# First layer's shared expert: its product groups two by two at four beats of a run

## What was changed

`SLOTS`, the beats of a run at which a group stands, goes from eight to four; at each of the four, two groups stand one behind the other: `up(j)` and `down(j - 1)`, or the last `down` of a sequence and the first `up` of the next. The first slot used, beat 10 of run 4, holds one group. Runs 16 and 17 keep one group at a slot, and run 17 gets a sixth slot. `made` is emptied first in, first out. In even runs the scatter of the rows goes from beat 16 to 20, the output of the shared expert from 6 to 11, the totals from 8 and 10 to 13 and 14, and their store from 15 to 18.

```diff
-SLOTS = (1, 5, 9, 13, 17, 21, 24, 27)
-SLOTS_LATE = {UNITS: (1, 5, 9, 11, 13, 15, 17, 19, 21, 23, 25, 27, 29), UNITS + 1: (2, 6, 9, 12, 14)}
+SLOTS = (3, 10, 17, 24)
+SLOTS_LATE = {UNITS: (1, 5, 9, 11, 13, 15, 17, 19, 21, 23, 25, 27, 29), UNITS + 1: (2, 6, 9, 12, 14, 17)}
...
                     while made:
-                        st.halve(*made.pop())
+                        st.halve(*made.pop(0))
                     slots = SLOTS_LATE.get(u, SLOTS)
-                    if k in slots and u >= 4 and (u > 4 or k >= SLOTS[2]) and groups:
-                        group(*groups.pop(0))
+                    if k in slots and (u > 4 or u == 4 and k >= SLOTS[1]):
+                        for g in groups[0:1 if u >= UNITS or (u, k) == (4, SLOTS[1]) else 2]:
+                            group(*g)
+                            groups.pop(0)
...
-                            if k == 16:
+                            if k == 20:
                                 st.scatter(n - 2)
                         if 0 <= n - 3 < B - 2:
-                            if k == 6:
+                            if k == 11:
                                 st.output(n - 3)
-                            if k in (8, 10):
-                                st.total(n - 3, k // 10, use())
-                            if k == 15:
+                            if k in (13, 14):
+                                st.total(n - 3, k - 13, use())
+                            if k == 18:
                                 st.store_total(n - 3)
```

## The computation

```python
x = _layernorm(x + _L0_attn_ref(x, ...))
...
    routing_output = expert_out.sum(axis=0)
    shared = jax.nn.relu(xf @ sw1 + sb1) @ sw2 + sb2
    return (routing_output + shared).reshape(B, S, D)
...
x = _layernorm(x + _L0_ffn_ref(x, ...))
x = _layernorm(x + _L1_attn_ref(x, ...))
x = _layernorm(x + _L1_ffn_ref(x, ...))
```

## The kernel as it stood

| | before |
|---|---|
| median of 3 executions | 2007.56 us (2003.97 to 2016.42) |
| the profiled execution's own time | 2002.42 us |
| its span in the profile | 2000.7 us |
| mean granted TensorE clock | 0.931 |
| TensorE matmul busy | 1793.0 us (90%) |
| VectorE busy | 1171.9 us (59%) |
| ScalarE busy | 814.1 us (41%) |
| GpSimd busy | 849.1 us (42%) |

### One profiled run, no edit

One profiled execution on the slowest core, in us unless ns is written; L12 is line 12 of the kernel. 1 busy time (PEld: TensorE's weight loads), 2 busy tenths in 40 slices (PEclk: granted clock), 3 DMA queues, 4 the chain that ended last, 5 costly groups with the idle time before them and its releaser, 6 DMA issues.

```text
span 2000.7 us, 27884 instructions
## 1 busy us (share of the span) xinstructions
PE 1793.0 (90%) x9472; PEld 1213.6 (61%) x9472; DVE 1171.9 (59%) x3557; ACT 814.1 (41%) x1567; POOL 849.1 (42%) x873
## 2 busy tenths in 40 slices
PE   5798999999989898698988887999999999999987
PEld 3465555555555555577766665666666666666665
DVE  4546555555655551345565566667676767576765
ACT  2324444444444444365544442333333333333422
POOL 1002343435253434444544635454545465444432
PEclk7658989898999999899998998999999999999999
DMA  8525252534343401254552434424334343423223
GB/s 165 97 32 81 74 98 70 94 73 90 72 86 68 104 12 43 90 163 153 135 143 67 112 91 125 106 84 109 95 94 116 91 109 84 111 60 106 85 69 100
DMA packets 121759, 187.81 MB, mean 94 GB/s; under 512 B 16404, under 2 KB 74900, under 8 KB 121620
## 3 DMA queue, kind: packets, MB, share of 16 engines
q1 hardware_dynamic: 116532, 172.68, 35.0%
q0 software_dynamic: 4608, 12.59, 1.9%
q10 hardware_dynamic: 480, 0.79, 0.3%
HBM read 112.07 MB, written 31.98 MB: 72 GB/s over the span
## 4 chain that ended last, share of the span: by engine, by line
PE 30%; DVE 10%; POOL 7%; ACT 4%; issue 4%; DMA 2%; SPq 1%; ACTq 0%; POOLq 0%; DVEq 0%
PE l_ps L64 15%; PE l_ps L2701 4%; PE l_ps L2531 3%; PE l_ps L2576 2%; PE l_ps L2590 2%; POOL l_h_hl L1981 1%; POOL l_rot L1911 1%; DVE l_hidden L2282 1%; PE l_ps L2565 1%; DMA s_pieces<-in_f_w_dram 1%; DVE l_z L2031 1%; PE l_ps L2685 1%; POOL l_probs L1937 1%; POOL l_probs L1942 1%; DVE l_ps L2073 1%
## 5 line engine op out<-in xcount | busy, mean ns | idle before, releaser
L64 PE MATMUL l_ps<-l_fxt,l_f_w 128*128 128x512 f32 x1584 | 432.1, 410 | 10.6 <-DVE l_f_w L2001 4.8
L64 PEld LDWEIGHTS l_ps<-l_fxt,l_f_w 128*128 128x128 f32 x1584 | 295.2, 193 | 87.3 <-issue 12.9
L762 DVE CUSTOM_DVE_ANT_0 l_ps<-l_ps,l_causal 128x128 f32<-128x128 f32 (+3 forms) x512 | 240.4, 514 | 150.5 <-PE l_ps L999 142.6
L1981 POOL TENSOR_TENSOR l_h_hl<-l_hidden,l_h_hl 128x512 fp32r<-128x512 f32 x96 | 132.0, 1376 | 257.8 <-ACT l_h_hl L2441 257.7
L2073 DVE CUSTOM_DVE_ANT_0 l_ps<-l_ps,l_band 128x192 f32<-128x192 f32 (+1 forms) x512 | 164.1, 362 | 90.7 <-PE l_ps L2576 89.9
L999 PE MATMUL l_ps<-l_k_st,l_q_st 48*128 48x128 f32 (+3 forms) x512 | 174.8, 426 | 23.7 <-issue 13.8
L1012 PE MATMUL l_ps<-l_q_st,l_k_st 50*128 50x128 f32 (+3 forms) x512 | 175.7, 408 | 12.4 <-DVE l_ft L818 6.4
L2381 ACT ACTIVATE l_probs<-l_ps 128x320 f32<-128x320 f32 (+1 forms) x256 | 117.2, 458 | 130.6 <-PE l_ps L2565 68.7
L999 PEld LDWEIGHTS l_ps<-l_k_st,l_q_st 48*128 48x128 f32 x512 | 91.0, 216 | 117.5 <-issue 94.1
L2701 PE MATMUL l_ps<-l_h_hl,l_f_w 128*128 128x512 f32 x576 | 153.1, 401 | 6.0 <-POOL l_h_hl L1981 6.0
L2576 PE MATMUL l_ps<-l_k_st,l_q_st 48*128 48x192 f32 (+1 forms) x512 | 130.3, 307 | 28.2 <-ACT l_probs L2381 11.8
(11 more groups left out here) (245 smaller groups left out, 3379.9 us busy)
## 6 DMA issues: line engine op xcount, KB each, us to landing
l_f_w<-gu_scratch SPq DMA_DIRECT2D x68, 512.0 KB, 3.3
s_pieces<-in_f_w_dram SPq DMA_DIRECT2D x72, 256.0 KB, 4.1
l_f_w<-down_scratch SPq DMA_DIRECT2D x68, 256.0 KB, 3.2
l_q_st<-l_qk SPq DMA_DIRECT2D x96, 128.0 KB, 4.6
l_q_st<-l_rot_hl SPq DMA_DIRECT2D x96, 128.0 KB, 4.5
l_k_st<-l_qk SPq DMA_DIRECT2D x90, 128.0 KB, 6.6
gu_scratch<-l_o_hl SPq DMA_DIRECT2D x12, 512.0 KB, 2.9
s_rows<-in_f_tiles_dram SPq DMA_DIRECT2D x12, 384.0 KB, 3.4
```

What stands on the lines that cost most here:

```text
L64: ins = pe.matmul(out, w[:, i, k, wcols], x[:, j, k, xcols], start=(n == 0), stop=(n == 3 * blocks - 1))
L762: ins = dve.tensor_tensor_reduce(out=tile, in0=tile, in1=causal[:, S - wide:S], scale=1.0, scalar=-3.0e38, op0=ALU.add, op1=ALU.max, accum ...
L1981: pool.tensor_tensor(h_hl[:, r, 1], hidden[:, r], raw(h_hl[:, r, 0]), ALU.subtract).then_inc(h_lo, 1)
```

## Measured

Run time went up by 2.3%.

The changed kernel took 2049.84 us (median of 4, 2044.52 to 2054.69) against 2008.14 us for the kernel before (the three executions of the table and one more): a ratio of 1.0228, 95% interval 1.0178 to 1.0277. It is 2.3% slower, and the whole interval lies above 1. The profiled execution of after took 2046.46 us, span 2044.7 us. Its mean granted TensorE clock is 0.908, where it was 0.931.

What follows compares the result with a forecast made beforehand. TensorE was taken to set the time where the groups stand (u = 4 to 15). Pairing's -5 to 0 us, waits' +3 to +5 us and unsized helps gave about -1 us: 2006 us, no change, range 1994 to 2021 us.

Steps and rivals of the forecast that it cites:

- No seam shows that pairing could close: Where groups stand, a group's following scores and weights start with no gap; saving at most 0.1 us a pair, up to 5.
- Six bare beats: Behind each pair, six beats without a group make TensorE wait more often for VectorE's row maxima: +3 to +5 us.
- the two rows that the prediction counted: TensorE's waits for row maxima in 230 to 700 us: 4.4 us before `up`, 3.7 us before scores, 8.1 together.
- the halved products are never waited for: Halved products are used seven beats later and never waited for; counted as a help, with no size given.
- The sum: Whole kernel: -5 to 0 and +3 to +5 us were summed to about -1 us.
- The moved stages: More even placing of totals and output was to work toward faster; no size given.
- The other side, 2026 us: Bare beats run at VectorE's pace, each pair costs 0.4 us net, 18 in all; slower by over 1% got 0.13.

## Looking back

### Why the prediction was wrong

The prediction was 2006 us, no change, from 1994 to 2021 us; the kernel took 2049.84 us. It added up a saving by pairing, a cost of waits and a small help by the moved stages, and took without saying so that every product keeps its length. That unsaid term, the clock, is the step that failed: it was put at nothing and cost some 54 us. (A group is six 128x128 by 128x512 products of the shared expert; a pair is two groups in a row; a beat is one tile of scores and one of transposed scores, the "weights"; a bare beat is one without a group.)

**The main cause, which the sum did not have.** With two groups at each of four beats, six to eight beats lie between one pair and the next, in place of two or three. TensorE works there mostly on narrow products (48 or 50 rows, or 32 columns), and where it also has to wait in such a stretch, the clock that is granted to it falls from 2.4 to 1.2 GHz. In the changed kernel it did so just as a pair began at 466.9 us, behind 6.8 us of such work with 1.6 us of waits for VectorE in it; that pair took 4.53 us where the one before it, at full clock, took 2.99. From 200 us to the start of the routed experts TensorE spent 192 us at 1.2 GHz, against 82 us before, and its mean clock there went from 0.94 to 0.86. With the groups put back on eight beats, and all else as changed, it was 61 us and 0.95, and the kernel took 1979.12 us: the pairing alone costs 71 us. Pairs taken apart by one beat, which leaves the long stretches but no twelve products in a row, were as slow as the pairs within their spread (2041.45 us). And 176 added full products brought the clock back to 0.94 when they stood in those stretches, but only to 0.88 when they stood at the pairs. By these, the falls come from the long stretches between the pairs, not from the bursts.

What in a stretch brings the clock down is shown by the trace, not by a run of its own. Two stretches of the changed kernel hold the same products in the same order. Through the one without a long wait, 7.56 us, the clock stayed at 1.00. In the other it fell at 317.1 us inside a wait of 2.88 us for GpSimd, and 7.04 us of narrow products behind the wait did not bring it back. Of the stretches longer than 6.4 us, all 21 with 1.20 us or more of idle time had a fall, none of the 12 with 0.55 us or less. The added products that raised the clock also cut the idle time from 67 to 28 us, so no run shows how much of a fall is owed to the waits and how much to the lack of full products around them.

How much of the 71 us is the clock? The products that ran at 1.2 GHz took some 77 us longer in the changed kernel than the same products between the same neighbours at full clock, and some 24 us longer with eight beats: an estimate of 54 us for the clock (53.7 before rounding). TensorE's busy time grew by 49 us, so the pairing itself saved about 5. Its idle time grew by 22 us (45.1 to 66.9); the waits that grew most, from eight beats to the changed kernel, are those for GpSimd's masks (0.7 to 11.3 us), for ScalarE's copies of the products with the values (3.2 to 8.6 us) and for one halved product (4.3 us). 54 - 5 + 22 is the 71 us. The waits cost more than their own length, as they also bring the clock down.

The Trainium skill, in "TensorE: Matmul & The Clock Gate", section "Part 1: The HAM clock gate", says that the slow clock is the default and that activity releases it; this case's trace agrees as far as that the clock came back while the pair behind 325.2 us ran, though not in the 7.04 us of narrow products ahead of it. Its section "HAM oscillation — how this bites in real kernels" tells of bursts that start slow each time because TensorE stood idle before them; the trace agrees, with short waits between narrow products in place of one wait for a DMA: 1.6 us in four waits ahead of the pair at 466.9 us.

**"No seam shows that pairing could close", at most 5 us.** The reason was wrong and the size nearly right. A pair at full clock takes 2.99 us against 3.20 for two single groups, 0.21 us a pair where at most 0.1 was allowed, up to 10 us over 46 pairs; by the busy time with the clock's part taken out, about 5 us of it arrived. The saving was judged by the gap ahead of a group, which shows none, and not by the pitch from one product to the next in a longer run of products.

**"Six bare beats", waits for row maxima, +3 to +5 us.** The bare beats were the right place to look, but only their waits were counted, at their own length. Those waits did not grow: in 230 to 700 us the two rows that the prediction counted went from 8.1 to 4.7 us, and all waits for row maxima from 11.5 to 11.4. What changed is where they stand: 1.6 us of them lie in the stretch ahead of the pair at 466.9 us, and the clock falls there. TensorE's idle time up to the routed experts grew by 10.5 us all the same, through waits for GpSimd and ScalarE that the prediction had left out. That the halved products are never waited for held nearly: new is one wait of 4.3 us for one, which ends at 821 us.

**The sum.** Its two ranges, -5 to 0 and +3 to +5, add up to -2 to +5 us. The -1 us of the forecast needs the help of the moved stages, which was given no number.

**The moved stages, counted in as a small help.** They were worth 25 us: with eight beats and only the moved scatter, output, totals and store (and the order of the halving and the late beats that go with them), the kernel was 1.2% faster than before. Its idle time fell from 56.4 to 45.1 us, and the estimated cost of the clock from 33 to 24 us. Which of the moves does it was not tried. So the change of 42 us is a sum of about -25 and +71, within the 4 us by which the kernel before differed between the two rounds (2008.14 and 2004.09 us).

**The other side, 2026 us.** The case that the prediction made against itself was that the bare beats run at VectorE's pace, at 0.4 us a pair. It was looked for in the right place, with the wrong price, and so with less than half the size. VectorE's waits do stand ahead of some of the falls, but what they cost by themselves did not grow.

### What to carry to other kernels

Where TensorE alternates full products with narrow ones and has short waits, spread the full ones evenly: here bunching them left stretches in which waits of 1 to 3 us in all let the clock fall, and the work behind it paid for it. A wait in such a stretch costs more than its length. Read the granted clock beside the idle time in every stretch, and treat the length of a product as something that a schedule can change. Before splitting the credit of a change that moves several stages, put one part back alone: here a gain of 25 us was hidden under a loss of 71.

### What the runs showed of the hardware

- The clock stayed at 1.00 through 7.56 us without a full product in which TensorE was idle for 0.55 us (213.18 to 220.74 us). With the same products and a wait of 2.88 us among them it fell inside the wait (317.1 us). Behind 6.8 us with four waits of 1.6 us together, none longer than 0.75, it fell as well.
- Narrow work did not bring the clock back: it stayed at 1.2 GHz from 317.1 to 325.24 us, in which TensorE was 7.04 us busy on narrow products. With the pairs taken apart by one beat it stayed there for 8.65 us, 8.46 of them busy:
```profile
364.18:372.83 8.65, 8.46 (x36) 4.17 (x36) 3.13 (x11) 2.37 (x6) 1.11 (x1) 0.50 0.19 52
```
- More work brought more clock: 176 added products of 128x128 by 128x512 in the stretches between the pairs took the clock up to the routed experts from 0.86 to 0.94, though the kernel still took 22 us more than without them (2071.48 against 2049.84 us).
- Scores (48 rows) and weights (50 rows) in different halves of the array's rows start within 0.01 us of each other in the rows shown. A full product put between scores and weights took 0.43 us to the next start, against 0.27 us in a group of six.
- Two groups of six without anything between them take 2.99 us, two single ones 3.20 us.
